# Two-layer adaptive-norm network on one core: chunk 0's SiLU in halves, its rows modulated in the experts' tail, three quarters of the MLP's gather issued inside the state space stage

**Profile.** How to read it: one execution, slowest core, us unless ns; L and a number is a source line. 1 busy time by engine, 2 the same in 40 slices (tenths; PEclk the granted TensorE clock), 3 DMA queues, 4 the chain that set the end, 5 groups by cost and what they waited for, 6 DMA issues and landing times. The chain is left out here.

```text
span 1712.6 us, 26215 instructions
## 1 busy us (share of the span) xinstructions
PE 1439.4 (84%) x8892; PEld 778.3 (45%) x8892; DVE 1321.8 (77%) x2119; ACT 1130.9 (66%) x2281; POOL 927.7 (54%) x602
## 2 busy tenths in 40 slices
PE   5888999999976895768798898998999989947768
PEld 2541222222224443645466575665656656614422
DVE  2329999999408314527999999999999999999742
ACT  3323677777854333448787978879788797875347
POOL 0000000000010223457999999999999999999703
PEclk8875899999996897769799999999999999958869
DMA  6411112222028345833454554546455554554222
GB/s 256 166 37 43 34 29 78 78 79 83 4 49 296 109 137 194 297 87 86 112 140 101 138 133 113 136 112 140 120 126 126 124 125 105 132 124 116 64 102 99
DMA packets 153864, 198.28 MB, mean 116 GB/s; under 512 B 17743, under 2 KB 124407, under 8 KB 152195
## 3 DMA queue, kind: packets, MB, share of 16 engines
q1 hardware_dynamic: 141443, 162.88, 35.3%
q0 software_dynamic: 5168, 18.63, 3.3%
q10 hardware_dynamic: 7120, 15.09, 2.4%
HBM read 150.68 MB, written 45.82 MB: 115 GB/s over the span
## 5 line engine op out<-in xcount | busy, mean ns | idle before, releaser
L2089 DVE TENSOR_TENSOR_SCAN shared<-ssm_psum,ssm_state,shared 128x256 f32<-128x256 f32 x1024 | 675.0, 723 | 20.8 <-ACT ssm_state L1976 12.2
L1989 ACT ACTIVATE ssm_psum<-shared,ssm_a 128x256 f32<-128x256 f32 x1024 | 443.4, 468 | 157.6 <-DVE shared L2089 147.4
L1682 POOL TENSOR_TENSOR shared<-shared,ssm_bc 128x1024 f32<-128x1024 f32 x256 | 509.3, 2000 | 32.7 <-DVE shared L2089 14.5
L735 ACT ACTIVATE att_probs<-att_psum 128x1024 f32<-128x1024 f32 x256 | 248.3, 1021 | 75.5 <-PE att_psum L662 72.9
L1659 POOL TENSOR_TENSOR shared<-shared,ssm_bc 128x1024 f32<-128x1024 f32 x144 | 287.9, 2000 | 10.2 <-DMA shared<-drive_rows 10.2
L776 DVE TENSOR_REDUCE att_rowmax<-att_psum 128x1 f32<-128x512 f32 x448 | 277.5, 681 | 3.6 <-PE att_psum L635 1.9
L1805 PE MATMUL ssm_psum<-shared,ssm_select 128*32 128x256 f32 x2048 | 166.8, 416 | 81.1 <-POOL shared L1682 80.4
L604 POOL COPY att_v<-v_tokens 128x128 f32<-128x128 f32 x8 | 2.3, 292 | 299.1 <-ACT att_out L729 299.1
L635 PE MATMUL att_psum<-att_k,att_q 32*128 32x512 bf16 x448 | 138.1, 398 | 9.9 <-DVE att_rowmax L776 7.3
L1720 PE MATMUL ssm_psum<-ssm_h,late_weights 128*128 128x256 f32 x512 | 133.3, 422 | 8.7 <-ACT shared L1949 6.7
L2074 DVE TENSOR_TENSOR shared<-shared,ssm_psum 128x1024 f32<-128x1024 f32 x112 | 133.4, 1191 | 8.5 <-DMA shared<-drive_rows 8.5
(11 more groups left out here) (267 smaller groups left out, 1786.1 us busy)
## 6 DMA issues: line engine op xcount, KB each, us to landing
shared<-drive_rows SPq DMA_DIRECT2D x256, 256.0 KB, 4.4
qkv_wmod<-in_wmod SPq DMA_DIRECT2D x8, 1536.0 KB, 12.2
shared<-in_x SPq DMA_DIRECT2D x8, 1024.0 KB, 5.1
late_weights<-in_we SPq DMA_DIRECT2D x8, 1024.0 KB, 13.1
ssm_bc<-bc_rows SPq DMA_DIRECT2D x32, 256.0 KB
drive_rows<-ssm_delta SPq DMA_DIRECT2D x64, 128.0 KB, 1.7
drive_rows<-ssm_du SPq DMA_DIRECT2D x64, 128.0 KB, 1.8
sorted_results<-moe_y ACTq DMA_DIRECT2D x23, 256.0 KB, 2.0
```

Source lines behind the costliest of these rows:

```text
L735: nc.scalar.activation(probs[:, u % RING, :].rearrange("p (j t) -> p j t", j=2), ps_s[u % 2], ACT.Exp).then_inc(exp_done, 1)
L1682: nc.gpsimd.tensor_tensor(read(Q), drive(Q), bc[:, c % 2, 1, gr, :].unsqueeze(1).to_broadcast([P, J, SW]), ALU.mult).then_inc(read_done, 1)
L1989: nc.scalar.activation(ps_decay[n % HALF_BANKS][:, i], rep[:, s % 2, 0, j, :], ACT.Exp, scale=amat[:, t, gr, j:j + 1]).then_inc(decay_done, 1)
L2089: nc.vector.tensor_tensor_scan(drive(Q)[:, j, :], ps_decay[(2 * Q + j // 2) % HALF_BANKS][:, j % 2], drive(Q)[:, j, :], state[:, t, gr, j: ...
```

**Old kernel.**

| | before |
|---|---|
| time, median of 3 runs (lowest to highest) | 1716.96 us (1713.76 to 1719.62) |
| time of the profiled execution | 1714.88 us |
| its span in the trace | 1712.6 us |
| mean granted TensorE clock | 0.882 |
| busy PE / DVE / ACT / POOL | 84% / 77% / 66% / 54% |
| DMA | 198.28 MB, mean 116 GB/s |

**Computes.**

```python
# x: 2048 tokens x 512 features, fp32
h = layernorm(x) * (1 + ca) + sa;  x = x + ga * attention(h)          # layer 0
h = layernorm(x) * (1 + cb) + sb;  x = x + gb * experts(h)            # 8 experts, argmax routing
h = layernorm(x) * (1 + ca1) + sa1                                    # layer 1
u, gate = split(h @ W_in.T, 2)                                        # 1024 channels each
u = silu(causal_conv(u, 4 taps) + conv_b)
dt, B, C = split(u @ Wx.T, [32, 48]); each through rmsnorm
delta = softplus(dt @ Wdt.T + dt_bias)
state = exp(delta * A) * state + (delta * u) * B;  y = sum(state * C) # scan over the tokens, 16 states
x = x + ga1 * (((y + u * D) * silu(gate)) @ W_out.T)
h = layernorm(x) * (1 + cb1) + sb1
t = h[:, perm] in 16 heads of 32;  t = gelu(t @ up) @ down;  x = x + gb1 * t[:, unperm]
```

**Modification.** Four edits. The SiLU of chunk 0 is taken in two halves, the first as soon as its four channel tiles are convolved, and TensorE begins the rows with that half. Chunk 0's two token tiles are modulated where they are turned, in the experts' tail, and `modulate(0)` is gone; the matmuls for the gate row move between the second and the third projection. The result of the state space stage is stored to two DRAM tensors, chunks 0 to 5 and chunks 6 and 7; GpSimd gathers the first at the end of the state space stage, and the MLP gathers only the second, and takes its means in two groups of blocks. The last chunk's output part of tile 6 is issued between the last two sums.

```diff
@@ experts, scalar
-                nc.scalar.copy(hnt[:, HN_SLOT[c], :, at:at + P], ps_hn[t % len(ps_hn)].rearrange("p (k t) -> p k t", k=KT)).then_inc(hn_out, 1)
+                turned_rows = ps_hn[t % len(ps_hn)].rearrange("p (k t) -> p k t", k=KT)
+                if c >= 1:
+                    nc.scalar.copy(hnt[:, HN_SLOT[c], :, at:at + P], turned_rows).then_inc(hn_out, 1)
+                else:
+                    for k in range(KT):
+                        last = nc.scalar.activation(hnt[:, HN_SLOT[c], k, at:at + P], turned_rows[:, k], ACT.Identity,
+                                                    bias=g.mod[:, 1, SHIFT_A, k:k + 1], scale=g.mod[:, 1, SCALE_A, k:k + 1])
+                    last.then_inc(hn_out, 1)
@@ state_space, sync: store
-                sp.dma_start(xdst[:, :, c * SW:(c + 1) * SW], xout[:]).then_inc(x3_stored, 16)
+                dst, at = (scratch.x3, c * SW) if c < EARLY else (scratch.x3_rest, (c - EARLY) * SW)
+                sp.dma_start(dst.rearrange("(k p) t -> p k t", p=P)[:, :, at:at + SW], xout[:]).then_inc(x3_stored, 16)
@@ state_space, gpsimd, behind the last unit
+            pool.wait_ge(gate_mm, SCH * DP)
+            pool.wait_ge(x3_stored, 16 * EARLY)
+            for k in range(KT):
+                pool.indirect_dma_start(g.late[:, k * T:k * T + EARLY * SW], None, scratch.x3,
+                                        bass.IndirectOffsetOnAxis(ap=g.perm[:, k:k + 1], axis=0)).then_inc(g.early_in, 16)
@@ state_space, tensor
             def rows(c):
-                pe.wait_ge(u_done, c + 1)
                 for t in range(DT):
+                    if c == 0 and t == 0:
+                        pe.wait_ge(half_done, 1)
+                    if t == (DT // 2 if c == 0 else 0):
+                        pe.wait_ge(u_done, c + 1)
                     last = nc.tensor.matmul(bank("rows", c)[0:ROWS, 0:SW], wx[:, t, :], u[:, c % 2, t, :], start=(t == 0), stop=(t == DT - 1))
...
+                if (kind, i) == ("proj", 2):
+                    gate_rows()
...
-            for q in range(UNITS - LAG, UNITS):
-                sum_states(SCH - 1, q)
-            for t in (DT - 2, DT - 1):
-                last_output(t)
+            sum_states(SCH - 1, UNITS - 2)
+            last_output(DT - 2)
+            sum_states(SCH - 1, UNITS - 1)
+            last_output(DT - 1)
@@ state_space, scalar
             exp_and_log()
-            modulate(0)
             act.dma_start(win[:, :, DI:], d["win"].rearrange("(k p) m -> p k m", p=P)[:, :, DI:]).then_inc(g.win_in[1], 16)
+            copy_u(0, 0)
+            copy_u(0, 1)
             act.wait_ge(row_mm, 1)
             nc.scalar.copy(gate_row, psum[:, 7, :]).then_inc(row_out, 1)
-            copy_u(0, 0)
-            copy_u(0, 1)
             copy_u(0, 2)
             copy_u(0, 3)
+            act.wait_ge(conv_out, DT // 2)
+            nc.scalar.activation(u[:, 0, 0:DT // 2], u[:, 0, 0:DT // 2], ACT.Silu).then_inc(half_done, 1)
             modulate(1)
             copy_gate(0, 0)
             copy_gate(0, 1)
             act.wait_ge(weights_in, 16 * 7)
             act.wait_ge(g.hn_stored[2], 16 * HN_SLOT[1:].count(2))
-            silu_u(0)
+            act.wait_ge(conv_out, DT)
+            nc.scalar.activation(u[:, 0, DT // 2:], u[:, 0, DT // 2:], ACT.Silu).then_inc(u_done, 1)
+            exp_and_log()
@@ permuted_mlp (x in late_weights, centred and square in the shared tile, two banks for the means)
-                pool.indirect_dma_start(x[:, k, :], None, scratch.x3, bass.IndirectOffsetOnAxis(ap=g.perm[:, k:k + 1], axis=0)).then_inc(x_in[k // 2], 16)
+                pool.indirect_dma_start(x[:, k, EARLY * SW:], None, scratch.x3_rest, bass.IndirectOffsetOnAxis(ap=g.perm[:, k:k + 1], axis=0)).then_inc(x_in, 16)
...
-            for k in range(KT):
-                if k % 2 == 0:
-                    pe.wait_ge(x_in[k // 2], 32)
-                for i in range(NCH):
-                    last = nc.tensor.matmul(ps_stat[32 * i:32 * (i + 1), :], g.inv_d[:, 0:32], x[:, k, i * W:(i + 1) * W], start=(k == 0), stop=(k == KT - 1))
-            last.then_inc(stat_mm, 1)
...
+            for n, blocks in enumerate(GROUPS):
+                pe.wait_ge((g.early_in, x_in)[n], 16 * KT)
+                for k in range(KT):
+                    for i in blocks:
+                        last = nc.tensor.matmul(ps_stat[n][32 * i:32 * (i + 1), :], g.inv_d[:, 0:32], x[:, k, i * W:(i + 1) * W], start=(k == 0), stop=(k == KT - 1))
+                last.then_inc(stat_mm, 1)
+                pe.wait_ge(mean_out, n + 1)
+                for i in blocks:
+                    spread(mean_rows, i).then_inc(spread_done, 1)
```

More of the change, by code:

```diff
@@ L49 @@
 TSLOTS = 4
+EARLY = 6
 HN_SLOT = (TSLOTS - 1,) + tuple(c % (TSLOTS - 1) for c in range(T // SW - 1))
@@ L1467, in state_space @@
              "gate_mm gate_out gate_done ygate_done out_mm x3_done x3_stored xres_in").split())
-        row_mm, row_out, wout_gated, tap_done = sem("row_mm"), sem("row_out"), sem("wout_gated"), sem("tap_done")
+        row_mm, row_out, wout_gated, tap_done, half_done = (sem(n) for n in ("row_mm", "row_out", "wout_gated", "tap_done", "half_done"))
         gate_row = xout[:].rearrange("p k s -> p (k s)")[:, 0:D]
@@ L1475, in state_space @@
         hsrc = scratch.hn.rearrange("(k p) t -> p k t", p=P)
-        xdst = scratch.x3.rearrange("(k p) t -> p k t", p=P)
         AT = {0: [("proj", 0), ("proj", 1)],
@@ L1712, in wait_bank, with rows_of @@
                     pe.wait_ge(*released(*ORDER[n - 2]))
+            def rows_of(c):
+                return h[:, c % 2] if c >= 1 else first_h
             def project(c, pair):
-                if pair == 0:
-                    pe.wait_ge(h_done, c + 1)
+                if pair == 0 and c >= 1:
+                    pe.wait_ge(h_done, c)
                 for i in range(2):
@@ L1719, in project @@
                     for k in range(KT):
-                        last = nc.tensor.matmul(halves("proj", c, pair)[:, i], win[:, k, m:m + P], h[:, c % 2, k, :], start=(k == 0), stop=(k == KT - 1))
+                        last = nc.tensor.matmul(halves("proj", c, pair)[:, i], win[:, k, m:m + P], rows_of(c)[:, k, :], start=(k == 0), stop=(k == KT - 1))
                 last.then_inc(proj_done, 1)
@@ L1760, in gate_project @@
                     for k in range(KT):
-                        last = nc.tensor.matmul(halves("gate", c, pair)[:, i], win[:, k, m:m + P], h[:, c % 2, k, :], start=(k == 0), stop=(k == KT - 1))
+                        last = nc.tensor.matmul(halves("gate", c, pair)[:, i], win[:, k, m:m + P], rows_of(c)[:, k, :], start=(k == 0), stop=(k == KT - 1))
                 last.then_inc(gate_mm, 1)
@@ L1829, in misc, with gate_rows @@
                     output(c, i)
-            for k in range(KT):
-                last = nc.tensor.matmul(psum[:, 7, k * P:(k + 1) * P], g.mod[:, 1, GATE_A, k:k + 1].to_broadcast([P, P]), g.ident[:],
-                                        start=True, stop=True)
-            last.then_inc(row_mm, 1)
+            def gate_rows():
+                for k in range(KT):
+                    last = nc.tensor.matmul(psum[:, 7, k * P:(k + 1) * P], g.mod[:, 1, GATE_A, k:k + 1].to_broadcast([P, P]), g.ident[:],
+                                            start=True, stop=True)
+                last.then_inc(row_mm, 1)
             for kind, c, i in FIRST:
@@ L1866, in modulate @@
             def modulate(c):
-                if c >= 1:
-                    act.wait_ge(x_in[c % 2], 16 * ((c + 1) // 2))
+                act.wait_ge(x_in[c % 2], 16 * ((c + 1) // 2))
                 for k in range(KT):
-                    src = h[:, c % 2, k, :] if c >= 1 else first_h[:, k, :]
-                    last = nc.scalar.activation(h[:, c % 2, k, :], src, ACT.Identity, bias=shift[:, k:k + 1], scale=scale[:, k:k + 1])
+                    last = nc.scalar.activation(h[:, c % 2, k, :], h[:, c % 2, k, :], ACT.Identity, bias=shift[:, k:k + 1], scale=scale[:, k:k + 1])
                 last.then_inc(h_done, 1)
@@ L2150, in permuted_mlp @@
         rows = sb("mlp_rows", [P, NCH, KT], U32)
-        x = g.run[:, 0:KT * T].rearrange("p (k t) -> p k t", k=KT)
-        centred = sb("mlp_centred", [P, KT, T])
+        x = g.late[:, 0:KT * T].rearrange("p (k t) -> p k t", k=KT)
+        centred = g.run[:, 0:KT * T].rearrange("p (k t) -> p k t", k=KT)
+        square = g.run[:, KT * T:2 * KT * T].rearrange("p (i k t) -> p i k t", i=NCH, k=KT)
         up = sb("mlp_up", [P, KT, MM])
@@ L2159, in permuted_mlp @@
         psum = ctx.enter_context(nc.psum_tensor("mlp_psum", [P, 8, W], F32))
-        square = sb("mlp_square", [P, NCH, KT, W])
         mean_rows = sb("mlp_mean_rows", [P, W])
@@ L2164, in permuted_mlp @@
         ps_wide = [psum[:, i, :] for i in range(NCH)]
-        ps_stat, ps_var = psum[:, 4, :], [psum[:, b, :] for b in (5, 6)]
+        ps_stat, ps_var = [psum[:, b, :] for b in (4, 7)], [psum[:, b, :] for b in (5, 6)]
```

(33 more changed lines are left out.)

**Outcome.** New time over old: 0.9972, so close to no change.

| | before | after |
|---|---|---|
| time, median of 20 runs (lowest to highest) | 1717.10 us (1713.71 to 1719.88) | 1712.47 us (1706.93 to 1715.18) |
| ratio, 95% interval | | 0.9972 [0.9964, 0.9980] |
| time of the profiled execution | 1714.88 us | 1708.99 us |
| its span | 1712.6 us | 1707.2 us |
| mean granted TensorE clock | 0.882 | 0.886 |

The account below looks back on a forecast made before the run. One long chain of stages, so stage starts count, with VectorE and GpSimd full mid state space stage. Front 7, minus 0.5 for ScalarE, plus 4.5 net for the MLP: 11 us below 1716.96, predicted 1706 us, range 1700 to 1712.5.

Parts of the forecast that it names:

- Front of the state space stage: Chunk 0's start: the rows end near 731.5 instead of 738.7, moving the whole stage 7 us earlier.
- The first convolution: VectorE at the state space stage's front: waits for taps landing at 711.22, so unmodulated projections gain it about 1 us.
- The longer work of ScalarE in the experts' tail: Experts' tail: modulated rows add some 2 us to ScalarE, where gathers leave gaps; 0.5 us charged.
- The last store shares the DMA engines with the early gather: State space stage's end: the last store, sharing the DMA engines with the early gather, comes 2 us later.
- Nothing else at the stage's end waits for the gather: State space stage's end: the forecast has no term for anything but the last store being held by the gather.
- The MLP starts its centring 6 us sooner: MLP: with three quarters of the gather issued early, centring starts about 6 us earlier; one block's means hide behind it.
- The order of the last outputs: Last chunk's end: reordered outputs count zero, as the seventh part delays the last sums by what it saves.
- The way to no gain: GpSimd's gating and loads hold the scans, and the last store queues behind the whole gather: about 1717 us; same 0.11.

Follow-up runs that it names:

- the front alone: Kernel before plus only chunk 0's SiLU in halves, its rows modulated in the experts' tail and the gate row's matmuls moved: 1711.11 us, ratio 0.9971.
- the gather part alone: Kernel before plus only the early gather, the two DRAM tensors and the MLP's means in two groups; last sums' order unchanged: 1718.60 us, ratio 1.0012.

**Why the prediction missed the size.**

The forecast was 11 us and the kernel became 4.6 us faster, 1717.10 to 1712.47, ratio 0.9972 [0.9964, 0.9980]. The side was right and the size was not. The main cause: a gather of 3 MB was set going just ahead of the last store and the end of the stage, and it held both, so that the stage ended 9.8 us after that store's issue instead of 3.2. That took back 6.6 of the 7.7 us by which that store came sooner. With the same gather issued earlier in the last chunk, the length was 3.3 us and the kernel took 1707.9, ratio 0.9942 [0.9925, 0.9960].

Step by step:

- *Front of the state space stage, 7 us.* Right in size. The split SiLU, the rows modulated ahead and the rows' matmuls in two halves ended the rows (of dt, B and C) 8.3 us sooner, 7.5 of them counted from the stage's own start, and the last store was issued 7.7 us sooner, 6.9 counted so. The first convolution, which before waited for a copy of ScalarE, now waits for a load, as said, but it won less than the 1 us that was said: VectorE began at 711.8, 0.4 us sooner than before, in a stage that itself began 0.8 us sooner. What made up for it was partly luck: the matmuls of the rows ran at a granted clock of 1.00 instead of 0.50 to 0.68, so the half that stands behind the last SiLU took 1.94 us and not half of 6.09, and no term of the sum had this clock. With the front alone the kernel took 1711.1, ratio 0.9971 [0.9960, 0.9982], as much as the whole change brought.
- *The longer work of ScalarE in the experts' tail, 0.5 us lost.* No such loss shows. From GpSimd's first gather of that tail to the start of the state space stage it took 38.2 to 38.8 us in the six kernels with the longer work, 38.4 in the changed one, and 38.4 and 38.5 in the two without it.
- *The last store shares the DMA engines with the early gather, 2 us lost.* This step failed: it measured 6.6 us. The forecast let the store share the engines with the gather. In the trace it did not share them at first, it stood behind: in the 4.25 us after its issue only the gather's packets moved, 1.47 MB, where the first packet of the store moved 0.9 us after its issue before. It landed 9.4 us after its issue beside a gather of 3 MB, 6.2 beside 2 MB, 2.8 to 3.0 with no gather under way. The Trainium skill, in DMA: Bandwidth & Descriptors, section Queues, rings and completion order, says that an engine takes turns between its queues, packet by packet. If the turns were equal in bytes too, half a megabyte at half of the 400 GB/s or so that the engines moved just then would need 1.3 us more than alone, an estimate; but the store's packets are of up to 1 KB and the gather's of up to 6 KB, so turns by packet need not be equal in bytes. Neither is what those first 4.25 us show, in which the store had no turn at all. The same section says that a completion's semaphore write lands only after every earlier write of that engine, across its queues. That alone does not explain the delay here, since the store's own packets came late. Why they did stays open.
- *Nothing else at the stage's end waits for the gather.* The forecast put nothing for this, without a reason, and that was wrong too. With the gather issued behind the store, the store landed in 3.0 us, but the stage ended 12.5 us after its issue, 0.4 us after the last gather transfer had landed. Such a kernel took 1715.9, ratio 0.9990 [0.9979, 1.0002]: a worse order, not a cure. In the changed kernel the last gather transfer landed at 1622.2 and the store at 1623.2, so a quick store alone would have ended the stage only about 1 us sooner.
- *The MLP starts its centring 6 us sooner, 6.5 us won.* Half right. From the stage's start to the first centring 18.8 us became 14.0, so 4.8, and 0.5 of it was lost behind. The gather had landed before the stage began; what remained was a weight load of 3.5 us, bias matmuls of 1.9 behind it, and 6.0 us of matmuls for the means, which began at a granted clock of 0.50, after 14.4 us of idle TensorE and the bias matmuls. A gather can't win more than that chain leaves.
- *The order of the last outputs, zero.* Right. From the end of GpSimd's last product to the store's issue it took 5.7 us instead of 5.5.

Taken together, store and MLP were forecast to win 4.5 us and lost 2.3: from the store's issue to the end of the span 91.2 us became 93.5. With the gather part alone the kernel took 1718.6, ratio 1.0012 [1.0000, 1.0023]. The way to no gain that the forecast named came true in its second half, the store behind the whole gather, and not in its first, GpSimd's gating: that ended at 739.7, just ahead of the first step sizes at 739.8.

**What to carry to other kernels.**

A transfer that is moved ahead of a stage's end is not hidden by that: ask what else has to land before the stage may end, and which of these now stands behind the new bytes. Count the engines' time for all outstanding bytes, not a share (here 1.9 MB of the gather were still to move when the store was issued), and put the early transfer where a stretch of compute follows it that is longer than its transfer. Here issues 60 to 100 us ahead of the stage's end turned a loss of 2.3 us, from the last store's issue to the end of the span, into a win of 4.7; in exchange VectorE waited 4.2 us longer for GpSimd, which is full there.

**What the runs showed of the hardware.**

- A store of 512 KB landed in 2.8 to 3.0 us with no gather under way at its issue, and in 6.2 and 9.4 us when it was issued 1.7 us behind the last of four indirect transfers of 2 and 3 MB in all (8.8 us with 3 MB and 1.5 us behind). In the 9.4 us case none of its packets moved in the first 4.25 us.
- The block's end waited for indirect transfers of GpSimd that no instruction waited for: it came 0.4 us after the last landing, the same step as behind a store elsewhere, and 7.0 us after GpSimd's last issue had ended, in the kernel that issued them behind the store. It was seen in one trace; whether GpSimd or the barrier holds it there was not tried.
- The 16 matmuls of the rows took 6.09 us at a granted clock of 0.50 to 0.68 behind 4.0 us of idle TensorE, and 1.91 and 1.94 us for 8 each at 1.00 where the engine had been idle for only 0.2 and 1.2 us.
